# Attention value sums of a graph network: the second matmul of each group in tiles of 32 rows by 64 columns, two groups together, and two of three weight products on GpSimd

## The edit

Each float32 matmul of 64 rows by 128 columns becomes two of 32 rows by 64 columns, one for each pair of heads. Four row tiles are the four pairs of heads, and the two column tiles take the even and the odd group of two, which are issued together: eight matmuls for two groups, where four stood. Each pair of heads has a bank of its own (4 to 7), with the even groups' sums in its lower 64 partitions and the odd groups' in its upper 64; the last matmuls add the halves with `ident2`, two identities on top of each other. The value table is kept by pairs of heads, with 64 columns in place of 128 for each head, and a window is loaded by one DMA in place of two, with half the bytes. TensorE's order becomes weights of two groups, then values of the two groups before them. VectorE makes one of the three products of a group, GpSimd two. The diff, cut to its core:

```diff
@@ -44,7 +44,9 @@
 BUFV = 4
 STEPSV = GV // BUFV
 WINV = P // 8
-VROW = (HEADS // 2) * P
+PAIRS = HEADS // 2
+VX = 2 * C
+VROW = 2 * VX
 VTAB_OUT = 2 * NB * 16
 assert NBK * AB == CH and NBK % 2 == 1 and GV * AV == CH and STEPSV * BUFV == GV
 KI = KH + 1
...
@@ -978,7 +979,8 @@
 
                 def loads_and_table(k, t, p, after):
                     loads(k, t, p, after)
-                    sp.dma_start(vtab[p, ds(t * NP, NP), :], s.vbd[:, p, ds(t, 1), :, :].rearrange("p b h x -> p (b h x)")[:, 0:VROW]).then_inc(s.v_out, 16)
+                    sp.dma_start(vtab[2 * p:2 * p + 2, ds(t * NP, NP), :].rearrange("f n x -> n f x"),
+                                 s.vbd[:, 2 * p:2 * p + 2, ds(t, 1), :, :].rearrange("p f b h x -> p f (b h x)")[:, :, 0:VROW]).then_inc(s.v_out, 16)
 
                 for v in range(SUBS):
                     dst_rows(0, v)
@@ -1143,9 +1145,8 @@
         def each(f, name, n, *args):
             return [f(f"{name}{u}", *args) for u in range(n)]
 
-        HH = HEADS // 2
-        HALF = D // 2
-        vw = each(sb, "vwin", BUFV, [P, P])
+        ROWS = 2 * WINV
+        vw = each(sb, "vwin", BUFV, [P, VX])
         Z = each(sb, "Z", BUFV, [P, AV, 2, P], FR)
         oh = each(sb, "oh_", BUFV, [P, AV, N], FR)
         At = each(sb, "At", BUFV, [P, N])
@@ -1153,14 +1154,15 @@
         maskv = sb("maskv", [P, CH, WINV])
...
-        smx = sb("smx", [P, 2, P])
-        outT = sb("outT", [P, 2, N])
+        smx = sb("smx", [P, PAIRS, P])
+        outT = sb("outT", [P, PAIRS, N])
+        ident2 = sb("ident2", [P, VX])
...
         def spread(eng, u, g, c):
-            weights = aparts[:, ds(g * AV + c, 1), :].bitcast(F).rearrange("p o (q h) -> p (o q) h", h=HH)
+            weights = aparts[:, ds(g * AV + c, 1), :].bitcast(F).rearrange("p o (q h) -> p (o q) h", h=2)
             mask = maskv[:, ds(g * AV + c, 1), :].rearrange("p o w -> p (o w)")
-            return eng.tensor_tensor(Z[u][:, c, :, :].rearrange("p k (f w h) -> p (k f) w h", f=2, h=HH),
-                                     weights.unsqueeze(2).to_broadcast([P, 4, WINV, HH]),
-                                     mask.unsqueeze(1).unsqueeze(3).to_broadcast([P, 4, WINV, HH]), ALU.mult)
+            return eng.tensor_tensor(Z[u][:, c, :, :].rearrange("p k (f w h) -> p (k f) w h", f=PAIRS, h=2),
+                                     weights.unsqueeze(2).to_broadcast([P, HEADS, WINV, 2]),
+                                     mask.unsqueeze(1).unsqueeze(3).to_broadcast([P, HEADS, WINV, 2]), ALU.mult)
 
         def rounds(eng):
             return eng.value_load(s.rounds2[0:1, 0:1], min_val=0, max_val=N // WINV) + 1
@@ -1223,9 +1225,8 @@
                     for u in range(BUFV):
                         first = sp.value_load(start3[0:1, ds(t * BUFV + u, 1)], min_val=0, max_val=N)
                         sp.wait_ge(sum_done, r * GV + t * BUFV + u + 1)
-                        for f in range(2):
-                            sp.dma_start(vw[u][f * HH * WINV:(f + 1) * HH * WINV, :],
-                                         vtab[f].rearrange("n (h x) -> (n h) x", h=HH)[ds(first * HH, HH * WINV), :]).then_inc(vw_in[u], 16)
+                        sp.dma_start(vw[u][:, :],
+                                     vtab.rearrange("f n (h x) -> f (n h) x", h=2)[:, ds(first * 2, ROWS), :]).then_inc(vw_in[u], 16)
                 sp.sem_inc(starts_read, 1)
                 sp.wait_ge(round_done, r + 1)
             for half in range(2):
@@ -1250,7 +1251,8 @@
                     for u in range(BUFV):
                         g = t * BUFV + u
                         pl.wait_ge(a_done, r * GV + g + 1)
-                        spread(nc.gpsimd, u, g, AV - 1).then_inc(z_pool_ready, 1)
+                        for c in range(1, AV):
+                            spread(nc.gpsimd, u, g, c).then_inc(z_pool_ready, 1)
 
         @block.scalar
         def _(act):
@@ -1267,66 +1269,73 @@
                         act.wait_ge(sum_done, n + 1)
                         nc.scalar.activation(At[u][:, :], s.ps[u][:, 0:N], ACT.Copy).then_inc(a_kept, 1)
             act.wait_ge(rsum_ready, 1)
-            act.wait_ge(all_done, 1)
-            act.activation(outT[:, 0, :], s.ps[6][:, 0:N], ACT.Copy, scale=rsum[:, 0:1]).then_inc(outT_kept, 1)
+            for f in range(2):
+                act.activation(outT[:, f, :], s.ps[4 + f][:, 0:N], ACT.Copy, scale=rsum[:, f:f + 1]).then_inc(outT_kept, 1)
 
         @block.tensor
         def _(pe):
             pe.sem_inc(a_done, FREE)
             pe.sem_inc(sum_done, FREE)
             pe.wait_ge(pm_ready, 1)
-            nc.tensor.transpose(s.ps[4][0:HEADS, 0:P], pm[:, :], s.ident[:, :]).then_inc(pm_turned, 1)
+            nc.tensor.transpose(s.ps[0][0:HEADS, 0:P], pm[:, :], s.ident[:, :]).then_inc(pm_turned, 1)
             pe.wait_ge(ones_ready, 1)
             pe.wait_ge(diag_ready, 1)
-            nc.tensor.matmul(s.ps[5][:, 0:HEADS], ones[0:HEADS, :], diag[:, :], start=True, stop=True).then_inc(max_done, 1)
+            nc.tensor.matmul(s.ps[1][:, 0:HEADS], ones[0:HEADS, :], diag[:, :], start=True, stop=True).then_inc(max_done, 1)
             pe.wait_ge(zero_ready, 1)
-            for f in range(2):
-                nc.tensor.matmul(s.ps[6 + f][:, 0:N], zero[:, 0:P], zero[:, :], start=True, stop=False)
+            for f in range(PAIRS):
+                nc.tensor.matmul(s.ps[4 + f][:, 0:N], zero[:, 0:P], zero[:, :], start=True, stop=False)
 
             def weights(r, t, u):
                 n = r * GV + t * BUFV + u
                 pe.wait_ge(a_kept, n + 1)
                 for c in range(AV):
                     pe.wait_ge(oh_ready, n * AV + c + 1)
-                    if c < AV - 1:
-                        pe.wait_ge(z_ready, n * (AV - 1) + c + 1)
+                    if c == 0:
+                        pe.wait_ge(z_ready, n + 1)
                     else:
-                        pe.wait_ge(z_pool_ready, n + 1)
+                        pe.wait_ge(z_pool_ready, n * (AV - 1) + c)
                     for part in range(2):
                         last = nc.tensor.matmul(s.ps[u][:, 0:N], Z[u][:, c, part, :], oh[u][:, c, :], start=(c == 0 and part == 0), stop=(c == AV - 1 and part == 1))
                 last.then_inc(a_done, 1)
 
             def values(r, t, u):
                 n = r * GV + t * BUFV + u
-                pe.wait_ge(a_kept, n + (FREE + 1))
-                pe.wait_ge(vw_in[u], (r * STEPSV + t) * 32 + 32)
-                for f in range(2):
-                    rows = slice(f * HH * WINV, (f + 1) * HH * WINV)
-                    last = nc.tensor.matmul(s.ps[6 + f][:, 0:N], vw[u][rows, :], At[u][rows, :], start=False, stop=False)
-                last.then_inc(sum_done, 1)
+                pe.wait_ge(a_kept, n + (FREE + 2))
+                for q in (u, u + 1):
+                    pe.wait_ge(vw_in[q], (r * STEPSV + t) * 16 + 16)
+                for f in range(PAIRS):
+                    for q in (u, u + 1):
+                        rows = slice(f * ROWS, (f + 1) * ROWS)
+                        side = slice(q % 2 * VX, (q % 2 + 1) * VX)
+                        last = nc.tensor.matmul(s.ps[4 + f][side, 0:N], vw[q][rows, :], At[q][rows, :], start=False, stop=False, tile_position=(f * ROWS, q % 2 * VX))
+                last.then_inc(sum_done, 2)
 
             def step(r, t, last=False):
-                for u in range(BUFV):
-                    if not last or u + 1 < BUFV:
-                        weights(r, t + (u + 1) // BUFV, (u + 1) % BUFV)
-                    values(r, t, u)
+                for u in (2, 3):
+                    weights(r, t, u)
+                values(r, t, 0)
+                if not last:
+                    for u in (0, 1):
+                        weights(r, t + 1, u)
+                values(r, t, 2)
 
             with pe.Fori(0, rounds(pe)) as r:
-                weights(r, 0, 0)
+                for u in (0, 1):
+                    weights(r, 0, u)
                 with pe.Fori(0, STEPSV - 1) as t:
                     step(r, t)
                 step(r, STEPSV - 1, True)
+            for f in range(PAIRS):
+                nc.tensor.matmul(s.ps[4 + f][:, 0:8], zero[:, 0:P], zero[:, 0:8], start=False, stop=True)
             pe.wait_ge(smx_ready, 1)
-            for f in range(2):
-                last = nc.tensor.matmul(s.ps[5][:, f:f + 1], smx[:, f, :], ones[:, 0:1], start=True, stop=True)
+            for f in range(PAIRS):
+                last = nc.tensor.matmul(s.ps[0][:, f:f + 1], smx[:, f, :], ones[:, 0:1], start=True, stop=True)
             last.then_inc(total_done, 1)
-            for f in range(2):
-                last = nc.tensor.matmul(s.ps[6 + f][:, 0:N], zero[:, 0:P], zero[:, :], start=False, stop=True)
-            last.then_inc(all_done, 1)
-            pe.wait_ge(outT_kept, 2)
+            pe.wait_ge(ident2_ready, 1)
+            pe.wait_ge(outT_kept, PAIRS)
             for b in range(NB):
-                for f in range(2):
```

(52 more changed lines are left out.)

## The computation

```python
N, E = (500, 16500); H, C = (8, 32)          # 8 heads of 32 channels
edge_index = jnp.stack([src, dst])           # outer names
...
v = (x @ Wv + bv).reshape(n, H, C)
dst = edge_index[0]                          # the outer src: summed by
src = edge_index[1]                          # the outer dst, sorted: values of
...
alpha = (q[dst] * key_j).sum(-1) / math.sqrt(C)
alpha = jax.nn.softmax(alpha, axis=0)        # over all edges
out = v[src] * alpha[:, :, None]
out = jax.ops.segment_sum(out, dst, num_segments=n)
return out.reshape(n, H * C) + bias
```

## Baseline

| | |
|---|---|
| time, median of 3 runs | 556.29 us (553.4 to 556.4) |
| profiled execution, its own time | 552.39 us |
| profiled execution, span | 550.6 us |
| TensorE busy | 403.9 us (73%) |
| VectorE busy | 327.1 us (59%) |
| GpSimd busy | 235.0 us (43%) |
| ScalarE busy | 79.3 us (14%) |
| granted TensorE clock, mean | 0.831 |
| TensorE busy from 440 to 540 us | 100.0 us of 100, granted clock 1.00 |
| VectorE busy from 440 to 520 us | 72.0 us of 80 |
| GpSimd busy from 440 to 520 us | 27.6 us of 80 |

### Profiler output for the unedited kernel

How to read it: one execution, slowest core, us unless ns; L and a number is a source line. 1 busy time by engine, 2 the same in 40 slices (tenths; PEclk the granted TensorE clock), 3 DMA queues, 4 the chain that set the end, 5 groups by cost and what they waited for, 6 DMA issues and landing times. The chain is left out here.

```text
span 550.6 us, 8181 instructions
## 1 busy us (share of the span) xinstructions
PE 403.9 (73%) x2204; PEld 288.7 (52%) x2204; DVE 327.1 (59%) x600; ACT 79.3 (14%) x139; POOL 235.0 (43%) x250
## 2 busy tenths in 40 slices
PE   0408376979899933829688869769453999999994
PEld 0206255756688922729457749639232555555552
DVE  3746143444345115436845838839469998888871
ACT  1202022212112101001001000001012222222220
POOL 1248767676666003052624655554603333333310
PEclk9956658585999995869869888868775999999998
DMA  5438733422215004163544544544400000000001
GB/s 154 104 119 221 184 91 82 132 81 79 78 23 135 1 0 113 41 184 106 161 119 145 150 152 139 175 130 126 119 4 20 20 24 24 27 25 24 26 21 38
DMA packets 30716, 49.48 MB, mean 90 GB/s; under 512 B 7760, under 2 KB 17698, under 8 KB 30567
## 3 DMA queue, kind: packets, MB, share of 16 engines
q1 hardware_dynamic: 21837, 33.86, 20.6%
q0 software_dynamic: 7040, 14.43, 10.5%
q10 hardware_dynamic: 1818, 0.94, 0.7%
HBM read 45.22 MB, written 3.98 MB: 89 GB/s over the span
## 5 line engine op out<-in xcount | busy, mean ns | idle before, releaser
L1010 POOL DMA_INDIRECT qg<-qtab,idx x88 | 85.1, 967 | 100.2 <-DVE pr L1099 47.1
L563 POOL DMA_INDIRECT mg<-mtab,src_i x88 | 96.2, 1093 | 40.5 <-issue 24.8
L1058 PE MATMUL psum<-kwe,st 128*128 128x256 f32 x264 | 80.1, 450 | 23.0 <-issue 15.6
L1058 PEld LDWEIGHTS psum<-kwe,st 128*128 128x128 f32 x264 | 57.8, 225 | 45.2 <-issue 34.0
L1296 PE MATMUL psum<-oh,Z 128*128 128x500 f32 x264 | 74.1, 417 | 5.1 <-DVE Z L1209 5.1
L1343 DVE TENSOR_SCALAR oh<-iota_n,src_f 128x500 fp32r<-128x500 f32 x135 | 71.4, 583 | 9.3 <-PE psum L1296 9.3
L742 DVE TENSOR_TENSOR X<-hid,maskw 128x792 f32<-128x792 f32 x33 | 32.0, 982 | 71.1 <-ACT hid L694 24.2
L1099 DVE TENSOR_TENSOR pr<-psum,qg 128x1024 f32<-128x1024 f32 x33 | 40.2, 1220 | 54.2 <-ACT qg L1025 25.2
L1209 POOL TENSOR_TENSOR Z<-aparts,maskv 128x256 fp32r x44 | 38.2, 872 | 77.2 <-PE psum L1296 68.0
L1296 PEld LDWEIGHTS psum<-oh,Z 128*128 128x128 f32 x264 | 47.5, 193 | 44.9 <-issue 26.6
L1046 PE MATMUL psum<-QT,ohT 125*128 125x256 f32 x352 | 53.4, 308 | 21.4 <-issue 21.0
(11 more groups left out here) (175 smaller groups left out, 331.8 us busy)
## 6 DMA issues: line engine op xcount, KB each, us to landing
ea<-in_ea SPq DMA_DIRECT2D x13, 768.0 KB, 14.9
rows<-dst_d SPq DMA_DIRECT2D x33, 128.0 KB
st<-in_ea SPq DMA_DIRECT2D x33, 128.0 KB
vwin<-vtab SPq DMA_DIRECT2D x88, 32.0 KB, 2.0
Tbd<-in_Tbd SPq DMA_DIRECT2D x1, 2176.0 KB
vtab<-vbd SPq DMA_DIRECT2D x8, 250.0 KB
srows<-src_d SPq DMA_DIRECT2D x1, 1750.0 KB
mg<-mtab,src_i POOLq DMA_INDIRECT x88
```

The costliest lines, as they stand in the source:

```text
L563: pl.indirect_dma_start(mg[k % 2][:, q * 4 + c, :], None, mtab, bass.IndirectOffsetOnAxis(s.src_i[:, at:at + 1], 0))\
L1010: pl.indirect_dma_start(qg[v][:, c, :], None, qtab, bass.IndirectOffsetOnAxis(idx[p][:, at:at + 1], 0))\
L1058: last = nc.tensor.matmul(s.ps[2 * v + c // 2][:, c % 2 * D:(c % 2 + 1) * D], st[v][:, c * P:(c + 1) * P], s.mv[p][:, :], start=True, stop ...
```

## Expected

TensorE was taken to bound the last stage at 2.60 us per group, falling to 2.27: 44 x 0.33 = 14.5 us gained, about 1.5 us given back by the tail, a sum of -13 us, so 543 us, range 535 to 555.

## Timing with the edit

The kernel now needs 3.4% less time.

| | before | changed |
|---|---|---|
| time, median of 10 runs | 555.73 us (550.31 to 559.89) | 542.06 us (532.86 to 546.45) |
| profiled execution, its own time | 552.39 us | 536.85 us |
| profiled execution, span | 550.6 us | 535.0 us |
| granted TensorE clock, mean | 0.831 | 0.851 |

The ratio is 0.9658, with a 95% interval of 0.96 to 0.9716. It compares undisturbed runs alone and so is lower than the ratio of the two medians, 542.06/555.73 = 0.975. The kernel is faster: by 13.7 us by the medians, and by 19.0 us (0.0342 x 555.73) by the ratio.

The account below looks back on a forecast made before the run.

Parts of the forecast that it names:

- TensorE bounds the stage before: Last stage: TensorE takes 2.60 us per group without a gap; VectorE (about 2.3 us) and GpSimd (0.87 us) wait for it.
- Eight tiles serve two groups at once: Value matmuls of the last stage: eight tiles working together could serve two groups in about 1.1 us.
- the allowance for issue: Value matmuls: issuing sixteen records with weight loads costs something, so 1.4 us for two groups was taken over about 1.1.
- The weight matmuls stay at 1.57 us per group: Last stage, TensorE: six weight matmuls keep 1.57 us per group; with 0.7 for values a group takes 2.27 us.
- VectorE falls to 1.95 us per group and stays below TensorE: Last stage: VectorE gives one product away, 2.3 - 0.39 = about 1.95 us per group, below TensorE's 2.27.
- may slow each other: Last stage: VectorE and GpSimd, both closer to TensorE's pace, might slow each other; no size given.
- The stage gains 14.5 us: Last stage: 0.33 us saved per group over 44 groups, 14.5 us in all.
- The step of 2.27 us per group: Last stage: TensorE's time per group falls from 2.60 to 1.57 + 0.7 = 2.27 us.
- GpSimd needs 1.75 us for two products: Last stage: GpSimd rises to 2 x 0.87 = 1.75 us per group, staying below TensorE.
- the rival forecast: Last stage: GpSimd products take 1.4 us each, setting 2.8 us per group, kernel about 566 us; slower by over 1%: 0.08.
- The end gives back 1.5 us: Kernel's tail: four banks to scale instead of two and sixteen float32 matmuls for eight transposes cost about 1.5 us.
- The smaller table is off the path: Value table: its smaller size was taken to be off the path, with no term in the sum.

## Review

### Why the prediction was right or wrong

The main cause of the gain is TensorE's time per group in the last stage, by two means of about the same size. The 44 groups took 117.6 us before and 103.0 us changed. With the order alone changed (weights of two groups, then values of two, in the old tiles) they took 109.7 us, so 7.9 us come from the order. With the tiles added and the products left where they were, the groups took 101.7 us, so 8.0 us come from the value matmuls of two groups working side by side in two column tiles. The product's move to GpSimd took 1.3 us back. The check from the other side agrees: in the changed kernel with both groups' value matmuls put on the same 64 columns the groups took 110.3 us, which leaves the order's share only. Together the two gave less than they could, because VectorE held the changed kernel at 2.24 us per group.

Point by point:

- **TensorE bounds the stage before: right.** With only TensorE's order changed, and the same work for VectorE, a group fell from 2.60 to 2.39 us. With only one product moved from VectorE to GpSimd a group still took 2.61 us, and the kernel 556.33 us, beside 553.56 before.
- **Eight tiles serve two groups at once: right, and the allowance for issue was too large.** I took 1.4 us for the value matmuls of two groups; they measured 1.02 us. With both groups on the same 64 columns the same sixteen records took 1.86 us. The Trainium skill's page "TensorEngine Tiling (Array Packing)", section Key Properties, says that different tiles can load weights and multiply in parallel; by that, the trace agrees, at 1.02 against 1.86 us.
- **The weight matmuls stay at 1.57 us per group: wrong, and with it the change of order was not priced at all.** Twelve in a row took 2.91 us, 1.46 per group, and values in lots of two groups took 0.94 us per group even in the old tiles, where they took 1.03. The same page of the Trainium skill, "TensorEngine Tiling (Array Packing)", in the same section, says that a change of tiling mode drains TensorE; by that, the trace agrees: a group had two changes before and has one now, and the one that is gone was worth 0.21 us per group. The two kinds of matmul differ in number format too, so the runs do not show that the tiling is what costs. The order alone made 7.9 us.
- **VectorE falls to 1.95 us per group and stays below TensorE: wrong.** This is the step that failed most. The sum was rounded down: 71.4/45 + 34.2/44 is 2.36 us and not 2.3, which leaves 1.97 after the 0.39. VectorE measured 2.24 us per group, was busy 20.00 of 20 us, and became the limit. The product that it gave away saved 0.34 to 0.39 us, and GpSimd's second product slowed its one-hots from 1.61 to 1.98 us or, against those with no GpSimd product beside them, by 0.37 us for each product. The tiles without the move ran at the same 4.47 us for two groups, and the kernel took 542.64 us (553.56 for the kernel before beside it), where the changed one has 542.06 (555.73 beside it). I had written that the two "may slow each other" and put no number on it, though the trace of the kernel before already had lots of three one-hots at 1.25 us and others at 1.61 us. With the second GpSimd product left out of the changed kernel, and its neighbour's used in its place, the groups came every 1.97 us and took 90.3 us. The page "SBUF — State Buffer" of the Trainium skill, section Who interferes with whom, says that a VectorE instruction in a 2-port mode and a GpSimd instruction shut each other out for a whole instruction, and that a VectorE instruction with both inputs in SBUF contends with a GpSimd instruction that reads SBUF; by that, the trace agrees in that both the one-hots and the products (whose inputs are both in SBUF) grow by a fixed 0.36 to 0.43 us per GpSimd product. It does not show that the block lasts the whole product, which takes 0.79 us, nor which mode the one-hots ran in.
- **The stage gains 14.5 us: it measured 14.6, by luck, as two errors cancelled.** The step of 2.27 us per group was TensorE's in the forecast. TensorE could go at 1.97 us, as the run with one GpSimd product left out shows, and VectorE held it at 2.24.
- **GpSimd needs 1.75 us for two products: near.** It took 1.52 to 1.58 us; the innermost runs of two elements in place of four did not slow it, so the rival forecast fell by which each product would take 1.4 us and the kernel 566.
- **The end gives back 1.5 us, for four banks to scale and sixteen small matmuls in place of eight transposes: mis-sized.** It gave back 5.0 us. From the last value matmul to the end of the span it took 15.5 us in place of 10.5. The last matmuls took 6.95 us for 32 records in place of 1.14 us for 8, at a granted clock of 0.50. If they had run at full clock, half of that would be 3.5 us, an estimate from their own duration.
- **The smaller table is off the path: borne out as far as it goes.** With 3 MB more of table writes, three more copies that nobody reads, the scores stage took 164.6 us, within the 161.7 to 176.2 us of the other runs. An effect of about 3 us is not excluded.

The terms of the last stage and the end give 14.6 - 5.0 = 9.6 us, where 13 were predicted. The medians moved by 13.7 us, and the ratio of 0.9658 gives 19.0. The 4 to 9 us beyond the stage and the end are not explained. The traces cannot place them: the first layer, which the change does not touch, took 207.7 to 218.8 us. The table may carry about 3 us of them. So the measured 542.06 us lies close to the forecast 543 in part by luck.

### What to carry to other kernels

Price the order of the work apart from its size: two kinds of matmul that alternate cost something at each change, and issuing them in lots of two groups gave as much here as the tiles did. Before work is moved from VectorE to GpSimd, look in the trace for instructions of the same line with two durations, and whether a GpSimd instruction stands beside the long ones. Here the difference, 0.36 us, was what each GpSimd instruction costs VectorE, and it was as large as what the move saves. When one engine's share is cut, work out the others' pace with their mutual slowing in it, since the engine that was to have slack at 1.95 us per group was the limit at 2.24.

### What was not expected of the hardware

- Changing between the full-array float32r matmuls and the tiled float32 ones has a price: 4.78 us for two groups with two changes, 5.20 us with four. Whether the tiling or the number format costs it was not tried.
- A GpSimd product of 0.79 us lengthens what VectorE does beside it by 0.36 to 0.43 us, be it one-hots or products.
- In all five traced runs with the new end (32 records after 1.8 us of idleness) the granted clock in the last matmuls was 0.50 to 0.57; in the three with the old end (8 records after 0.9 us) it was 1.00. That the longer wait is the reason was not tried.
